# Cross-attention and routed experts on one core: four places of an almost full TensorE are rewritten

**Trace summary.** One profiled execution on the slowest core, in us unless ns is written; L12 is line 12 of the kernel. 1 busy time (PEld: TensorE's weight loads), 2 busy tenths in 40 slices (PEclk: granted clock), 3 DMA queues, 4 the chain that ended last, 5 costly groups with the idle time before them and its releaser, 6 DMA issues.

```text
span 820.3 us, 19760 instructions
## 1 busy us (share of the span) xinstructions
PE 793.6 (97%) x6037; PEld 756.2 (92%) x6037; DVE 668.9 (82%) x1620; ACT 622.0 (76%) x1961; POOL 389.3 (47%) x535
## 2 busy tenths in 40 slices
PE   7999999999999999998999999999999999999994
PEld 6866999999999999888999999999999999999994
DVE  6778888888889878889688888788887878878882
ACT  4578898898888988844678877777787777778772
POOL 3021377787778766772334333333334442334443
PEclk9999999999999999999999999999999999999998
DMA  8055810410221020636376274455656556383312
GB/s 289 24 143 157 264 42 27 142 40 27 85 98 39 28 83 35 201 99 193 86 213 153 42 210 98 105 126 143 195 150 161 137 151 161 80 227 79 52 22 26
DMA packets 77788, 95.09 MB, mean 116 GB/s; under 512 B 10679, under 2 KB 65139, under 8 KB 77683
## 3 DMA queue, kind: packets, MB, share of 16 engines
q1 hardware_dynamic: 64243, 75.94, 30.2%
q0 software_dynamic: 13440, 17.90, 12.1%
HBM read 108.14 MB, written 30.23 MB: 169 GB/s over the span
## 4 chain that ended last, share of the span: by engine, by line
PE 86%; DVE 6%; ACT 2%; DVEq 2%; issue 2%; DMA 1%; POOL 1%; SPq 1%; POOLq 0%
PE banks L351 24%; PE banks L352 24%; PE banks L353 24%; PE banks L1423 4%; PE banks L1403 2%; PE banks L1584 2%; PE banks L1437 2%; DVEq L1634 1%; PE banks L1377 1%; PE banks L1353 1%; ACT prob L1093 1%; PE banks L1389 1%; DMA tok<-expert_in 1%; DMA wkv_sb<-in_L_xattn_Wkv 0%; PE banks L1556 0%
## 5 line engine op out<-in xcount | busy, mean ns | idle before, releaser
L351 PE MATMUL banks<-tok_t_hi,wgt_hi 128*128 128x256 f32 x704 | 199.7, 284 | 2.0 <-issue 1.6
L353 PE MATMUL banks<-tok_t_hi,wgt_lo 128*128 128x256 f32 x704 | 197.9, 281 | 0.0
L352 PE MATMUL banks<-tok_t_lo,wgt_hi 128*128 128x256 f32 x704 | 197.9, 281 | 0.0
L991 POOL DMA_INDIRECT result<-res,tok_id x72 | 127.4, 1770 | 139.3 <-ACT res L1228 116.4
L1093 ACT ACTIVATE prob<-banks,row_min 128x77 f32<-128x77 f32 x512 | 161.8, 376 | 2.9 <-DVE row_min L1801 2.9
L351 PEld LDWEIGHTS banks<-tok_t_hi,wgt_hi 128*128 128x128 f32 x704 | 134.3, 191 | 3.7 <-issue 3.6
L352 PEld LDWEIGHTS banks<-tok_t_lo,wgt_hi 128*128 128x128 f32 x704 | 133.5, 190 | 0.0
L353 PEld LDWEIGHTS banks<-tok_t_hi,wgt_lo 128*128 128x128 f32 x704 | 133.5, 190 | 0.0
L1093 ACT ACTIVATION_READ_ACCUMULATOR prob<-banks,row_min 128x1 f32 x512 | 131.1, 258 | 0.0
L351 PE MATMUL banks<-wgt_hi,hid_hi 128*128 128x256 f32 x360 | 105.0, 292 | 0.6 <-DVE hid_hi L2113 0.6
L352 PE MATMUL banks<-wgt_lo,hid_hi 128*128 128x256 f32 x360 | 101.7, 282 | 0.0
(11 more groups left out here) (277 smaller groups left out, 2224.1 us busy)
## 6 DMA issues: line engine op xcount, KB each, us to landing
wgt<-in_L_ffn_Wg SPq DMA_DIRECT2D x29, 704.0 KB
wgt<-in_L_ffn_Wu SPq DMA_DIRECT2D x29, 640.0 KB
wgt<-in_L_ffn_Wd SPq DMA_DIRECT2D x29, 640.0 KB
tok<-expert_in SPq DMA_DIRECT2D x32, 258.0 KB, 3.5
spare_wgt<-in_L_ffn_Wg SPq DMA_DIRECT2D x9, 704.0 KB, 4.4
spare_wgt<-in_L_ffn_Wu SPq DMA_DIRECT2D x9, 640.0 KB, 5.9
spare_wgt<-in_L_ffn_Wd SPq DMA_DIRECT2D x9, 640.0 KB, 6.1
valmat_f<-valmat_dram SPq DMA_DIRECT2D x4, 1197.0 KB, 6.3
```

Of the source, the lines that this page charges most:

```text
L351: nc.tensor.matmul(to, a[0], b[0], start=first, stop=False)
L352: nc.tensor.matmul(to, a[0], b[1], start=False, stop=False)
L353: return nc.tensor.matmul(to, a[1], b[0], start=False, stop=last)
L991: nc.gpsimd.indirect_dma_start(out, bass.IndirectOffsetOnAxis(ap=tok_id[:, t % NOTES, a:a + 1], axis=0), res[i][:, a, :], None, compute_op ...
```

**Timings so far.**

| what | us |
|---|---|
| median of 3 runs | 822.94 |
| the profiled execution | 822.03 |
| its span | 820.3 |
| TensorE (PE) busy | 793.6 (97%) |
| VectorE (DVE) busy | 668.9 (82%) |
| ScalarE (ACT) busy | 622.0 (76%) |
| GpSimd (POOL) busy | 389.3 (47%) |
| share of PE in the chain that ended last | 86% |

**Computes.**

```python
# x (4,1024,256), ctx_1024 (4,77,256), fside (4,16); 16 heads of 64; 9 experts, top 2; expert width 704
x = x + _L0_xattn_ref(ctx_1024, _layernorm(x), fside, fside, ln1_w, ln1_b, ln2_w, ln2_b, Wq, Wkv, Wout)
x = x + _L0_ffn_ref(_layernorm(x), Wr, Wg, Wu, Wd)

def _L0_xattn_ref(x, latents, shift, scale, ...):
    q = layernorm(latents, ln2_w, ln2_b) @ Wq;  k, v = split(layernorm(x, ln1_w, ln1_b) @ Wkv)
    q = q * (1 + scale) + shift                     # per head
    return concat_heads(softmax(q @ k.T / 8) @ v) @ Wout

def _L0_ffn_ref(x, Wr, Wg, Wu, Wd):
    probs = softmax(x @ Wr);  w, idx = top_k(probs, 2);  w = w / sum(w)
    return sum over the two experts e of w_e * ((silu(x @ Wg[e]) * (x @ Wu[e])) @ Wd[e])
```

**Patch.** Four parts. (1) The turned output weights come as an input of their own, laid out by the host, and are loaded by one more DMA of 1,024 KB ahead of the plain ones; the 16 transposes and their four copies on ScalarE are gone. (2) Around the loop's end (steps T and T+1) work is put in another order on GpSimd, ScalarE, TensorE and VectorE. (3) Between the loop and tile 3, VectorE computes the pair tiles' table before it splits tile 2's tokens, TensorE turns tile 3's tokens after the down product of tile 1 and not before it, and the small tiles' table is computed during tile 2; for that the tables' buffers lie where the first routed rows lay, and VectorE waits for the scatters of those. (4) At the end the last tile's third gate and up unit stands between the two halves of the down product of the tile before; ScalarE moves that tile's results after the last tile's hidden values; the last down product finishes its first half before it begins the second.

```diff
 # (1)
+            sp.dma_start(wout_t[:], wout_turned.rearrange("(k p) c -> p k c", p=P)).then_inc(wout_turned_loaded, 16)
...
-            for n in range(4):
-                to = fill(PREP_OUT + n)
-                for c in range(4):
-                    at = n % 2 * 4 + c
-                    mm = nc.tensor.transpose(to[:, c * P:(c + 1) * P], wout_sb[:, at, n // 2 * P:(n // 2 + 1) * P], ident[:])
-                mm.then_inc(prep_made, 1)
...
+    a = np.ascontiguousarray(inputs["L0_xattn_Wout"].T)
 # (2) GpSimd
+                if s == T:
+                    scatter(s - 5, c - 5)
...
-                if has(s, 4):
+                if has(s, 4) and s != T - 1:
                     scatter(s - 4, c - 4)
 # (2) ScalarE
+                if s == T:
+                    softmax_exp(s - 1, c - 1, 2)
...
+                if s == T:
+                    tok_move(0)
+                    early_round(0)
                 if has(s, 2):
                     prob_round(s - 2, c - 2, NG - 1)
 # (2) TensorE
+                if s == T:
+                    tok_turn(0)
                 if s == T + 1:
-                    gate_up(0, 0)
+                    gate_up(0, 0, between=lambda: turn_probs(s - 2, c - 2, NG - 1))
...
+                        if s == T and not g:
+                            turn_probs(s - 2, c - 2, NG - 1)
 # (2) VectorE
+                if s == T:
+                    all_logits(s - 3, c - 3)
+                    softmax_inv(s - 1, c - 1)
 # (3) VectorE
+                for i in range(2):
+                    dve.wait_ge(scattered[i], 32 * (T // 4))
...
             hid_rest(0, 2)
-            tok_rest(2)
-            settle()
-            hidden(1, 1)
             table_experts()
             table_rows()
+            tok_rest(2)
+            hidden(1, 1)
...
-            single_segments()
             hid_rest(1, 2)
-            single_rows()
+            zero_pads(1).then_inc(pads_zeroed, 1)
             settle()
-            zero_pads(1).then_inc(pads_zeroed, 1)
-            for t in range(EARLY - 1, NT):
+            last_early_step(EARLY - 1)
+            for t in range(EARLY, NT):
...
+            def last_early_step(t):
+                src = weights_of(t + 1)
+                hidden(t, 0)
+                rest_pieces(t + 1, 0, src)
+                hid_rest(t, 0)
+                hidden(t, 1)
+                rest_pieces(t + 1, 1, src)
+                tok_rest(t + 1)
+                hid_rest(t, 1)
+                single_segments()
+                hidden(t, 2)
+                single_rows()
+                hid_rest(t, 2)
 # (3) TensorE
+            for u in range(UNITS - 1):
+                gate_up(2, u)
+            down(1)
+            tok_turn(EARLY)
+            gate_up(2, UNITS - 1)
 # (4) TensorE
+            def last_step(t):
+                for u in range(UNITS - 1):
+                    gate_up(t, u)
+                down(t - 1, between=lambda: gate_up(t, UNITS - 1))
...
                 if t == NT - 1:
                     inner(0, 0, FC - 2)
+                    pe.wait_ge(hid_ready, UNITS_TO[t + 1])
+                    inner(0, FC - 2, FC - 1)
+                    last_inner(0).then_inc(down_done, 1)
                     pe.wait_ge(res_ready, BLOCKS_TO[t])
-                    inner(1, 0, FC - 2)
-                    pe.wait_ge(hid_ready, UNITS_TO[t + 1])
-                    for a in range(blocks):
-                        inner(a, FC - 2, FC - 1)
-                        last_inner(a).then_inc(down_done, 1)
+                    inner(1, 0, FC - 1)
+                    last_inner(1).then_inc(down_done, 1)
 # (4) ScalarE
-                        res_move(t - 1)
+                        if t < NT - 1:
+                            res_move(t - 1)
...
+            res_move(NT - 2)
             res_move(NT - 1)
```

More of the change, by code:

```diff
@@ L126, in down_pieces_to, with program @@
     return (t - EARLY) * (len(PIECES) - 2 * KT)
-def program(nc, x, ctx_rows, fside, ln1_w, ln1_b, ln2_w, ln2_b, wq, wkv, wout, wr, wg, wu, wd, out):
+def program(nc, x, ctx_rows, fside, ln1_w, ln1_b, ln2_w, ln2_b, wq, wkv, wout, wr, wg, wu, wd, wout_turned, out):
     valmat_dram = nc.dram_tensor("valmat_dram", (B, H, M, DE), F32).ap()
@@ L184, in program @@
         most = sb("most", [P, E])
+        tables = ExitStack()
+        by_expert = sb("by_expert", [P, 8, E], F32, tables)
+        count, tiles_of, tiles_upto, jump, tiles_ceil, start_row, rows_end, pair_rows = (by_expert[:, i, :] for i in range(8))
+        past = sb("past", [P, NP, E], F32, tables)
+        changed = sb("changed", [P, NP], F32, tables)
+        expert_f = sb("expert_f", [P, NP], F32, tables)
+        rank = sb("rank", [P, NP], F32, tables)
+        turns = sb("turns", [P, 2, NP], F32, tables)
+        tile_used = sb("tile_used", [P, E, MAX_TILES], F32, tables)
+        single_room = sb("single_room", [P, NS * SEGS], F32, tables)
+        capped = sb("capped", [P, E + 1], F32, tables)
+        seg_len = sb("seg_len", [P, SEGS], F32, tables)
+        seg_start = sb("seg_start", [P, SEGS + 1], F32, tables)
+        seg_upto = sb("seg_upto", [P, SEGS], F32, tables)
+        seg_jump = sb("seg_jump", [P, SEGS], F32, tables)
+        seg_expert = sb("seg_expert", [P, SEGS], F32, tables)
+        table_f = sb("table_f", [P, 2, NP], F32, tables)
+        single_f = sb("single_f", [P, 2, NS], F32, tables)
+        shifted = sb("shifted", [P, NP], F32, tables)
+        single_past = past[:].rearrange("p j e -> p (j e)")[:, 0:NS * SEGS].rearrange("p (k s) -> p k s", s=SEGS)
+        single_used = single_room[:].rearrange("p (k s) -> p k s", s=SEGS)
+        tables.close()
         xn = [sb(f"xn{i}", [P, 2, ROW]) for i in range(4)]
@@ L288, in program @@
         wgt_hi.append(sb("wgt_hi1", [P, WCOLS], F32R, ffn))
[L289 to L316, removed]
         wgt_lo.append(sb("wgt_lo1", [P, WCOLS], F32R, ffn))
@@ L370, in program @@
         wout_loaded = sem("wout_loaded")
+        wout_turned_loaded = sem("wout_turned_loaded")
         wr_cols_hi = sem("wr_cols_hi")
@@ L473, in program @@
         PREP_V = 0
-        PREP_OUT = PREP_V + PAIRS
-        PREP_WQ = PREP_OUT + 4
+        PREP_WQ = PREP_V + PAIRS
         PREP = PREP_WQ + PAIRS
@@ L1004, in _ @@
         def _(act):
-            def empty(n, to, src):
-                act.wait_ge(prep_made, n + 1)
-                nc.scalar.activation(to, src, ACT.Copy).then_inc(prep_moved, 1)
             def round_kv(pieces):
@@ L1031, in _ @@
                 nc.scalar.activation(v_last[:, c, :], src[:, (CR - 1) * P:BM], ACT.Copy).then_inc(prep_moved, 1)
-            for n in range(4):
-                half = slice(n % 2 * INNER // 2, (n % 2 + 1) * INNER // 2)
-                empty(PREP_OUT + n, wout_t[:, n // 2, half], prep_bank(PREP_OUT + n))
             act.wait_ge(halves_filled, 1)
@@ L1117, in step @@
                     nc.scalar.activation(row_sum[0][:, 1:2], eps[:], ACT.Silu)
-                if has(s, 1) and s > 1:
+                if has(s, 1) and 1 < s < T:
                     softmax_exp(s - 1, c - 1, 2)
@@ L1133, in step @@
                     softmax_exp(s, c, 2)
-                if s == T:
-                    tok_move(0)
-                    early_round(0)
                 if has(s, 3) and s - 3 < T - POOL_GAPS:
@@ L1229, in res_move @@
                                          ).then_inc(res_ready, 1)
+            def last_early_step(t):
+                src = weights_of(t + 1)
+                silu(t, 0)
+                round_pieces(t + 1, 0, src)
+                hid_round(t, 0)
+                silu(t, 1)
+                round_pieces(t + 1, 1, src)
+                tok_move(t + 1)
+                hid_round(t, 1)
+                act.wait_ge(last_stored, 16)
+                res_move(t - 1)
+                silu(t, 2)
+                hid_round(t, 2)
             def pair_step(t):
@@ L1245, in pair_step @@
                             round_down(t, own)
-                        if t == 2:
-                            act.wait_ge(last_stored, 16)
-                        res_move(t - 1)
+                        if t < NT - 1:
+                            res_move(t - 1)
             def single_step(t):
@@ L1283, in _ @@
             res_move(0)
[L1284 to L1288, removed]
+            last_early_step(EARLY - 1)
+            act.wait_ge(fresh_ready, 1)
+            act.wait_ge(pads_zeroed, 1)
+            act.wait_ge(sums_stored, 16 * (B + 1))
+            for t in range(EARLY, NT):
                 if is_pair(t):
@@ L1337, in _ @@
                 turned_kv(fill(PREP_V + c), PAIRS + c).then_inc(prep_made, 1)
-            pe.wait_ge(wout_loaded, 16)
-            for n in range(4):
-                to = fill(PREP_OUT + n)
-                for c in range(4):
-                    at = n % 2 * 4 + c
-                    mm = nc.tensor.transpose(to[:, c * P:(c + 1) * P], wout_sb[:, at, n // 2 * P:(n // 2 + 1) * P], ident[:])
-                mm.then_inc(prep_made, 1)
```

(32 more changed lines are left out.)

**Effect.** The kernel needs nearly the same time, 0.28% less.

| | median us | lowest to highest | runs |
|---|---|---|---|
| before | 822.84 | 820.85 to 824.13 | 17 |
| changed | 820.58 | 819.45 to 821.32 | 17 |

The ratio is 0.9972 with a 95% interval of 0.9965 to 0.9979: 2.3 us faster.

What follows compares the result with a forecast made beforehand. TensorE, busy 97% of the span, and the tail behind its last matmul were taken to bound the kernel. Terms -1.75, -0.5, -3.0 and +1.2 sum to -4.05 us: 818.9 us, range 816.5 to 821.4.

Steps and rivals of the forecast that it cites:

- Preparation: Before the loop: the 16 transposes leave the chain of waits and the extra load lands well before its use; -1.75 us.
- Loop's end: Where the loop ends: short waits of TensorE are reordered while VectorE stays nearly full; -0.5 us, between -1.5 and +0.7.
- Tile 3: At tile 3: token wait covered and clock kept up, about 4.3 us gained, 1.3 given back; -3.0 us.
- End: Kernel's tail: TensorE's wait shrinks about 0.6 us, but the tile before's results come 2.1 us later, delaying adds; +1.2 us.
- credit of 0.6 us for TensorE's shorter wait: At the end: TensorE loses its short wait for the last hidden values, about -0.6 us within the end's +1.2.
- The strongest way to the slower side: Late small table stalls tiles 3 and 4, clock falls (+3); loop's end gains nothing (+0.5), tail costs +0.9: 823.2 us.

**Why the prediction was right in direction and short in sum.**

The forecast was 818.9 us; measured were 820.58. The main cause of the outcome is that two parts gain (-1.9 and -3.4 us when the preparation and the way to tile 3 are put alone on the kernel before) and two parts lose (+1.7 us for the end alone; +1.1 us by medians for the loop's end, and 0.75 us between traces with and without it), and the two losses take back half of what the gains bring. The four add up to -2.5 us, near the -2.3 measured. Alone, the rewritten way to tile 3 makes the kernel 819.38 us, and all four parts together 820.58 us.

- **Preparation, foretold -1.75: held.** The 16 transposes stood on the chain of waits with 1.75 us, and the step said that they go and that the extra 1 MB lands in time. With this part alone the kernel took 820.82 us against 822.73, and a fixed step near the loop's end moved from 322.97 to 321.06 us in the traces. Between the means of all traces, five with this part and three without, that step moved 2.1 us.
- **Loop's end, foretold -0.5: this is the step that failed, by its sign.** The step took the reordering to shorten TensorE's short waits, without working any of them out. Shown: with the old order put back the kernel took 819.51 us in place of 820.58, and from the same loop step to tile 1's first matmul all five traces with the old order have 39.6 us and all three with the new one 40.4 (0.75 us between the means). TensorE stands 3.3 us in the new order and 2.3 in the old. The traces place the loss, though no run tested the wait by itself: up to tile 0's first matmul both orders take 24.8 us from that loop step, so the new wait of 1.2 us for tile 0's tokens, which stands in place of 1.3 us of waits for VectorE, costs nothing. Then the last transposes of probabilities, moved in between the halves of tile 0's first unit, wait 1.2 us for VectorE's split, where the old order waits 0.5 us, and TensorE is 0.7 us behind. VectorE is busy for 16.8 of the 20 us from 346 to 366, so what is put first there makes something else late. This step is off by 1.25 to 1.6 us, and the whole sum was short by 1.7; the end's miss, below, comes on top, and what the two gains brought beyond their terms goes off.
- **Tile 3, foretold -3.0: held.** The step was: the 2.8 us wait goes, the clock stays up (1.5 us), and 1.3 us come back. With this part alone the kernel took 819.38 us, 3.4 us less; the granted clock between 384 and 386 us rose from 0.50 to 1.00, and 20 matmuls began there in place of 10. Between the means of five traces with this part and three without it the stretch from tile 1 to tile 4 is 3.05 us shorter. What came back as new short waits is 0.8 us in the trace of this part alone, 1.9 in the changed kernel's and 1.4 in the mean of five, so the 1.3 us foretold was about right. The earlier table brought only part of its lead. Counted from tile 1's first matmul (362.60 before, 361.79 after), VectorE began to write it 1.4 us earlier (374.82 before, 372.62 after), but the weights' loads went out only 0.4 us earlier (375.75 and 374.55), since the queue of the SyncE engine was still issuing the nine stores that blank the regions' ends, up to 373.77 us. With this part alone those stores took 9.5 us in place of 10.2, the loads went out 1.0 us earlier, and TensorE hardly stood there (0.2 us). The start of the loads does not settle that wait by itself, though: in the changed kernel with only the new order inside the last down product left of the end, they also went out 1.0 us earlier, and TensorE stood 0.9 us for the weights.

Timeline of SyncE after: start, length, instruction.

```profile
363.58 10.19 SPq L718 DMA_DIRECT2D expert_in<-blank  x9
374.55 0.42 SPq L652 DMA_DIRECT2D wgt<-in_L_ffn_Wg  x1
```

and in the kernel before:

```profile
364.31 9.31 SPq L723 DMA_DIRECT2D expert_in<-blank  x9
375.75 0.42 SPq L657 DMA_DIRECT2D wgt<-in_L_ffn_Wg  x1
```

- **End, foretold +1.2: the mechanism held, the size was low.** The step was: the adds of the tile before start one unit later, must land before the last tile's may begin, and TensorE's shorter wait gives 0.6 us back. Put alone on the kernel before, the end took it from 822.75 to 824.47 us; with the end as it was before, the changed kernel took 817.92 us in place of 820.58. In the traces it costs 1.9 us from the last turn (the transposes of the last tile's tokens) to the last add, and this comes out of two distances. The second add of the tile before starts 2.4 us later after the last turn (20.2 against 17.8 us), where 2.1 was foretold. From it to the last tile's first add are 4.5 us before and 4.1 after: before, that add waited for ScalarE's result and started 0.7 us after the landing (809.74); after, it waits for the landing alone and starts 0.26 us behind it. So 0.4 to 0.5 us of slack is used up, and 2.4 less 0.5 is the 1.9 us. What failed is the credit of 0.6 us for TensorE's shorter wait. ScalarE has the last tile's first result 2.0 us earlier in the changed kernel, 19.6 us after the last turn in place of 21.6, and none of it counts, since the landing comes later. With only the new order inside the last down product left of the end, TensorE waited 2.0 us in place of 0.6 and the last add did not move by 0.1 us, as the first half of that product, for which the first add waits, ended no later. Of the 4.1 us, 3.8 are the transfer, from the add's start to its landing. The Trainium skill, page "DMA: Bandwidth & Descriptors", in its two cost components, puts most of a DMA's fixed 2.0 us down to the receipt of the write, heaviest for HBM; the 3.8 us measured here for an indirect add are longer than that figure, and that the receipt is the reason was not tested. The Trainium skill, page "DMA: Bandwidth & Descriptors", under "Two DMAs through the same engine are not ordered", says that only the completion semaphore orders a transfer that reads what an earlier one writes, which is why a tile's adds to rows that the next tile may also hold are waited for.

The strongest way to the slower side foretold a fall of the clock at tiles 3 and 4; no trace with the new way to tile 3 shows it: the waits there stay at 1.3 us or less and the granted clock at 1.00. How far single executions scatter mattered for the reading: at the last token turn the changed kernel's trace is 1.2 us behind that of the kernel with the end put back, which is the same program up to there; half of it is there by the step near the loop's end and half comes on the way to tile 3, so that this part looks like 2.2 us in the one pair of traces and is 3.05 us between the means of eight.

Not tried: the changed kernel with both losing parts put back. Whether it reaches the sum of the two gains is open. The new way to tile 3 was tried as a whole, so what its earlier table, its later turn of tokens and its later small table give each is not shown.

**What to carry to other kernels.**

Where one engine is full, do not stop at its last instruction: follow the tail behind it, and ask of every result that you delay what must complete before the next may start, since here one unit of TensorE's work (2.1 us) put in front of a result cost 1.9 us at the very end. A reordering around a pipeline's end is a gain only when each wait is worked out, transfer by transfer; the time between two fixed steps, compared over several traces, shows a loss of 0.75 us whose size the medians of a few runs barely tell. And where two releasers end within half a microsecond, the name in the profile can be the wrong one; the distance from each of them to what it released, compared with other traces, tells which one it was. And a wait of nearly 3 us on TensorE is worth more than its length, because the clock falls behind it (0.50 after the waits of 2.8, 3.3 and 3.3 us in the three kernels with the old way to tile 3), while waits of up to 2.0 us did not bring it down here.

**What the runs showed of the hardware.**

- At the end of the kernel an indirect add of 128 rows of 256 values keeps GpSimd for 1.56 us, and 3.8 us pass from its start to its landing in HBM; two adds of a tile start 1.87 us apart. Two adds earlier in the same trace (785.10 and 793.87 us) took 4.9 and 5.4 us to land.
- In these traces the first add of a tile started 0.8 us after ScalarE's result where it waited for that, and 0.26 us after the landing in the changed kernel, where it waited for the landing.
- Issuing nine stores of blank rows (129 KB each, the last 258 KB) took SyncE's queue 9.3 to 10.2 us, over a microsecond each with the load of a row number before each; it delayed loads whose data was ready.
- After 2.8 us of idleness the granted clock was 0.92 in the stretch from 382 to 384 us, 0.50 from 384 to 386 and 0.73 from 386 to 388; after waits of 0.9 to 1.3 us, and after one of 2.0 us near the end (with only the new order inside the last down product left of the end), it stayed at 1.00.
- The time from the last add to the end of the span is 7.8 to 8.1 us in all kernels.
